# Both banks of layer 0's scores in one softmax operation each, more unread steps, and a new order of steps

### What does this kernel compute?

```python
# layer 0 attention: B=16, S=256, D=128, HEADS=16, DIM_HEAD=64, SEG=64, P=16
h = rmsnorm(x, gamma)
q, k, v = jnp.split(h @ w_qkv, 3, axis=-1)          # folded to windows of SEG
k = jnp.concatenate([pmk, k], axis=3)               # 80 keys a window
v = jnp.concatenate([pmv, v], axis=3)
sim = jnp.einsum('bwhid,bwhjd->bwhij', q, k) * scale
sim = jnp.where((kj < 0) | (qi >= kj), sim, -jnp.inf)
attn = jax.nn.softmax(sim, axis=-1)
out = jnp.einsum('bwhij,bwhjd->bwhid', attn, v)     # then out @ w_out
# layer 0 feed-forward
h = jax.nn.silu(fp4_linear(x, w_gate)) * fp4_linear(x, w_up)
return fp4_linear(h, w_down)
# layer 1 attention: 16 sequences of 256
scores = jnp.einsum('bhqd,bhkd->bhqk', q, k) * scale + bias
attn = jax.nn.softmax(scores, axis=-1)
# layer 1 feed-forward: top 8 of 16 experts, and a shared one
# the whole
x = _layernorm(x + L0_attn(x)); x = _layernorm(x + L0_ffn(x))
x = _layernorm(x + L1_attn(x)); x = _layernorm(x + L1_ffn(x))
```

### Which lines change?

S0: the maxima of all 8 heads and then the shift of all 8 are one operation each over both banks (640 elements a row instead of 320, twice), and the matmuls signal once, after both banks. E0 is one exponential over 640 elements. D0 is one sum over 8 heads and one reciprocal. GpSimd's scaling and the transposes stay by bank. The matmuls of a block wait for the whole shift of the block before, where they waited for one bank. There are eight unread steps (two products of the identity with itself each) instead of five, three of them before the first projection. Layer 1's inverse sums go into `parts`, whose columns beyond 16 are zero, so their transposes take 80 and 72 columns where they took 8. TIMETABLE has a new place for nearly every step.

```diff
-        "rms": (1, 8),
+        "rms": (1, 9),
         "scale": (2, 11),
-        "mem": (9, 22),
-        "turn0": (3, 16),
-        "w0": (0, 4, 5, 6, 13, 19, 20, 45),
-        "qk0": (7, 10, 12, 14, 28, 29, 30, 32, 39, 40, 43, 48, 54, 57, 85, 96),
...
-        "S0": (17, 26, 37, 53, 64, 76, 109, 115),
-        "E0": (27, 31, 44, 61, 70, 83, 112, 123),
-        "D0": (25, 34, 52, 56, 75, 78, 114, 132),
+        "mem": (12, 33),
+        "turn0": (5, 19),
+        "w0": (0, 3, 4, 7, 13, 18, 22, 38),
+        "qk0": (14, 15, 16, 17, 32, 34, 35, 39, 43, 46, 47, 52, 72, 79, 92, 98),
...
+        "S0": (20, 29, 42, 51, 64, 80, 108, 115),
+        "E0": (27, 37, 44, 54, 75, 84, 111, 126),
+        "D0": (26, 40, 49, 57, 77, 86, 114, 131),
...
-        "warm": (15, 18, 59, 130, 148),
+        "warm": (6, 8, 10, 24, 112, 134, 149, 170),
...
-WARMS = 5
+WARMS = 8
...
                 elif kind == "S0":
...
+                    if (older := shifted0.before(step)):
+                        pe.wait_ge(*shifted0.after(older))
                     for par in range(2):
-
-                        if (older := shifted0.before(step)):
-                            pe.wait_ge(*shifted0.after(older, par + 1))
...
-                            if pair + 1 == PAIRS:
-                                mm.then_inc(scores0_full.sem, 1)
+                    mm.then_inc(scores0_full.sem, 1)
...
                     for t in range(QT):
-                        mm = pe.transpose(bank[0:HALF, t * P:(t + 1) * P], inv1[:, s, half, t * HALF:(t + 1) * HALF], ident[:, :])
+                        mm = pe.transpose(bank[0:ROUTED - t * HALF, t * P:(t + 1) * P], parts[:, 2 * s + half, t * HALF:], ident[:, :])
...
                 elif kind == "E0":
                     b = shifted0.number[("S0", *at)] % BUFFERS
-                    for par in range(2):
-                        act.wait_ge(*shifted0.after(("S0", *at), par + 1))
-                        part = e[:, b, par * 4 * KEYS0:(par + 1) * 4 * KEYS0]
-                        act.activation(part, part, ACT.Exp).then_inc(exp0_ready.sem, 1)
+                    act.wait_ge(*shifted0.after(("S0", *at)))
+                    all_heads = e[:, b, 0:HALF * KEYS0]
+                    act.activation(all_heads, all_heads, ACT.Exp).then_inc(exp0_ready.sem, 1)
...
                 elif kind == "S0":
                     b = shifted0.number[step] % BUFFERS
-                    for par in range(2):
-                        sc = scores[:, par, 0:4 * KEYS0].rearrange("p (h k) -> p h k", k=KEYS0)
-                        nm = neg_max[:, b, par * 4:(par + 1) * 4]
-                        dve.wait_ge(*scores0_full.after(step, par + 1))
-                        dve.tensor_reduce(nm, sc, AX, ALU.max, negate=True).then_inc(row_max.sem, 1)
-                        dve.wait_ge(*row_max.after(step, par + 1))
-                        to = e[:, b, par * 4 * KEYS0:(par + 1) * 4 * KEYS0].rearrange("p (h k) -> p h k", k=KEYS0)
-                        dve.tensor_tensor(to, sc, nm.unsqueeze(2).broadcast_to([P, 4, KEYS0]), ALU.add)\
-                           .then_inc(shifted0.sem, 1)
+                    sc = scores[:, :, 0:4 * KEYS0].rearrange("p b (h k) -> p b h k", k=KEYS0)
+                    nm = neg_max[:, b, 0:HALF].rearrange("p (b h) -> p b h", b=2)
+                    dve.wait_ge(*scores0_full.after(step))
+                    dve.tensor_reduce(nm, sc, AX, ALU.max, negate=True).then_inc(row_max.sem, 1)
+                    dve.wait_ge(*row_max.after(step))
+                    to = e[:, b, 0:HALF * KEYS0].rearrange("p (b h k) -> p b h k", b=2, k=KEYS0)
+                    dve.tensor_tensor(to, sc, nm.unsqueeze(3).broadcast_to([P, 2, 4, KEYS0]), ALU.add).then_inc(shifted0.sem, 1)
                 elif kind == "D0":
                     b = shifted0.number[("S0", *at)] % BUFFERS
-                    for par in range(2):
-                        four = slice(par * 4, (par + 1) * 4)
-                        dve.wait_ge(*exp0_ready.after(("E0", *at), par + 1))
-                        part = e[:, b, par * 4 * KEYS0:(par + 1) * 4 * KEYS0].rearrange("p (h k) -> p h k", k=KEYS0)
-                        dve.tensor_reduce(prob_sum[:, b, four], part, AX, ALU.add).then_inc(sums0.sem, 1)
-                        dve.wait_ge(*sums0.after(step, par + 1))
-                        dve.reciprocal(inv_sum[:, b, four], prob_sum[:, b, four]).then_inc(inverse0.sem, 1)
+                    dve.wait_ge(*exp0_ready.after(("E0", *at)))
+                    all_heads = e[:, b, 0:HALF * KEYS0].rearrange("p (h k) -> p h k", k=KEYS0)
+                    dve.tensor_reduce(prob_sum[:, b, :], all_heads, AX, ALU.add).then_inc(sums0.sem, 1)
+                    dve.wait_ge(*sums0.after(step))
+                    dve.reciprocal(inv_sum[:, b, :], prob_sum[:, b, :]).then_inc(inverse0.sem, 1)
...
+                    if step == inverse1.steps[0]:
+                        dve.wait_ge(parts_padded, 1)
+                    dve.reciprocal(parts[:, 2 * s + half, 0:QT * HALF], sums1[:, s, half, :]).then_inc(inverse1.sem, 1)
```

More of the change, by code:

```diff
@@ L151 @@
 TIMETABLE = {
-        "rms": (1, 8),
+        "rms": (1, 9),
         "scale": (2, 11),
-        "mem": (9, 22),
[16 rows of a table removed]
[L171 to L176, removed]
-        "warm": (15, 18, 59, 130, 148),
[L178 to L183, removed]
[15 rows of a table removed]
[L199 to L204, removed]
[8 rows of a table removed]
+        "mem": (12, 33),
[16 rows of a table added]
+        "gate": (117, 118, 201, 202),
+        "upper": (119, 121, 205, 206),
+        "qh": (122, 124, 129, 132, 140, 144, 147, 154, 155, 156, 123, 125, 130, 139, 143, 146, 152, 158, 162, 164,
+         207, 209, 212, 219, 223, 225, 233, 235, 236, 239, 208, 211, 216, 222, 224, 231, 234, 240, 244, 245),
+        "hT": (151, 160, 246, 252),
+        "down": (165, 254),
+        "warm": (6, 8, 10, 24, 112, 134, 149, 170),
+        "norm_ffn0": (167, 261),
+        "line": (30,),
+        "load1": (25, 36, 45, 76, 176, 186),
+        "loadb": (83, 93, 105, 116, 120, 128, 142, 145, 148, 171, 173, 178, 179, 196, 198, 203),
+        "loadr": (187,),
+        "loado": (242,),
[15 rows of a table added]
+        "gates": (309, 393),
+        "route": (310, 313, 315, 317, 388, 389, 391, 392),
+        "combT": (322, 400),
+        "up": (343, 344, 356, 359, 361, 362, 363, 378, 380, 387, 394, 395, 399, 404, 407, 410, 414, 420, 423, 426,
+         434, 436, 442, 445, 453, 458, 459, 462, 467, 473, 477, 485, 487, 496),
+        "mix": (352, 354, 357, 360, 365, 367, 374, 383, 384, 396, 397, 401, 408, 412, 415, 417, 419, 421, 424, 430,
[8 rows of a table added]
 }
@@ L301, in network @@
         ln_eps, std = sb("ln_eps", [P, 1]), sb("std", [P, QT])
-        sums1, inv1 = (sb(x, [P, SEQS, 2, QT * HALF]) for x in ("sums1", "inv1"))
+        sums1 = sb("sums1", [P, SEQS, 2, QT * HALF])
         invT = sb("invT", [HALF, 2, SEQ])
@@ L407, in wait_emptied @@
                 engine.wait_ge(*final.after(("norm_ffn1", step[1])))
-        scores0_full, row_max = marks("scores0_full", ("S0",), 2), marks("row_max", ("S0",), 2)
-        shifted0, exp0_ready = marks("shifted0", ("S0",), 2), marks("exp0_ready", ("E0",), 2)
-        sums0, inverse0, probs0 = (marks(x, ("D0",), 2) for x in ("sums0", "inverse0", "probs0"))
+        scores0_full, row_max = marks("scores0_full", ("S0",)), marks("row_max", ("S0",))
+        shifted0, exp0_ready = marks("shifted0", ("S0",)), marks("exp0_ready", ("E0",))
+        sums0, inverse0 = marks("sums0", ("D0",)), marks("inverse0", ("D0",))
+        probs0 = marks("probs0", ("D0",), 2)
         turned0_full, pT0_ready = marks("turned0_full", ("T0",), 2), marks("pT0_ready", ("T0",), 2)
@@ L1204, in _ @@
                     dve.wait_ge(*exp1_ready.after(("E1", s, half, PAIRS - 1)))
-                    dve.reciprocal(inv1[:, s, half, :], sums1[:, s, half, :]).then_inc(inverse1.sem, 1)
+                    if step == inverse1.steps[0]:
+                        dve.wait_ge(parts_padded, 1)
+                    dve.reciprocal(parts[:, 2 * s + half, 0:QT * HALF], sums1[:, s, half, :]).then_inc(inverse1.sem, 1)
                 elif kind == "N1":
@@ L1400, in _ @@
                     b = shifted0.number[("S0", *at)] % BUFFERS
+                    pool.wait_ge(*inverse0.after(step))
                     for par in range(2):
-                        pool.wait_ge(*inverse0.after(step, par + 1))
                         part = e[:, b, par * 4 * KEYS0:(par + 1) * 4 * KEYS0].rearrange("p (h k) -> p h k", k=KEYS0)
```

### What does the profiler show before the change?

One profiled execution on the slowest core, in us unless ns is written; L12 is line 12 of the kernel. 1 busy time (PEld: TensorE's weight loads), 2 busy tenths in 40 slices (PEclk: granted clock), 3 DMA queues, 4 the chain that ended last, 5 costly groups with the idle time before them and its releaser, 6 DMA issues.

```text
span 199.0 us, 5146 instructions; the slowest of 8 cores (195.7 to 199.0 us)
## 1 busy us (share of the span) xinstructions
PE 186.1 (94%) x1804; PEld 156.2 (78%) x1804; DVE 156.3 (79%) x509; ACT 137.9 (69%) x389; POOL 84.8 (43%) x110
## 2 busy tenths in 40 slices
PE   7699999999899879999999999999999899999991
PEld 6488798898568777686787879768787899989990
DVE  1549999999999589799998669877964888749863
ACT  3366678747896515899978956988997536836752
POOL 1158306993343532200031924530053855747840
PEclk9969999999999999999999999999999999999998
DMA  4899081013931068532052084404394000094100
GB/s 101 193 222 209 33 101 33 22 20 84 206 93 40 10 189 182 113 109 53 3 136 92 24 195 174 158 2 114 61 334 130 13 0 0 3 262 163 31 0 28
DMA packets 13498, 19.56 MB, mean 98 GB/s; under 512 B 1792, under 2 KB 10656, under 8 KB 13472
## 3 DMA queue, kind: packets, MB, share of 16 engines
q1 hardware_dynamic: 13472, 19.23, 39.0%
HBM read 18.37 MB, written 0.85 MB: 97 GB/s over the span
## 4 chain that ended last, share of the span: by engine, by line
PE 40%; DVE 24%; DMA 17%; ACT 12%; issue 4%; SPq 2%; POOL 0%; DVEq 0%; ACTq 0%; POOLq 0%
DMA raw<-in_w_qkv 5%; PE scores L823 4%; PE outs L866 4%; ACT e L1050 4%; PE turned L839 4%; PE shared L766 4%; DMA raw<-in_experts 4%; DVE e L1178 3%; DVE neg_max L1175 3%; DMA v<-comb_scratch 3%; PE shared L631 2%; DVE prob_sum L1186 2%; DMA inverse_scratch<-invT 2%; DMA spread<-inverse_scratch 2%; PE outs L750 2%
## 5 line engine op out<-in xcount | busy, mean ns | idle before, releaser
L1050 ACT ACTIVATE e<-e,neg_max 128x256 f32<-128x256 f32 x64 | 31.8, 501 | 1.5 <-DVE neg_max L1199 1.4
L1434 POOL TENSOR_TENSOR h_lo<-pT,h_hi 128x256 fp32r<-128x256 f32 x31 | 22.4, 740 | 12.4 <-ACT h_hi L1100 12.0
L1199 DVE CUSTOM_DVE_ANT_0 e<-scores,bias 128x256 f32<-128x256 f32 x64 | 23.3, 420 | 5.2 <-PE scores L823 4.7
L631 PE MATMUL shared<-xT_hi,w_hi 128*128 128x256 f32 x64 | 20.6, 321 | 2.4 <-DVE xT_lo L1154 1.2
L1397 POOL TENSOR_TENSOR w_lo<-raw,w_hi 128x512 fp32r<-128x512 f32 x6 | 7.6, 1270 | 26.7 <-ACT w_hi L968 26.7
L633 PE MATMUL shared<-xT_hi,w_lo 128*128 128x256 f32 x64 | 18.8, 293 | 0.0
L632 PE MATMUL shared<-xT_lo,w_hi 128*128 128x256 f32 x64 | 18.7, 293 | 0.0
L1100 ACT ACTIVATE h_hi<-pT 128x256 fp32r<-128x256 f32 x31 | 12.3, 417 | 9.1 <-DVE pT L1347 6.1
L823 PE MATMUL scores<-kT,qT 64*128 64x256 f32 x128 | 18.1, 402 | 0.2 <-DVE neg_max L1199 0.2
L839 PE MATMUL turned<-ident_x,e 128*128 128x128 f32 x128 | 16.9, 275 | 0.2 <-ACT pT L1012 0.2
L1409 POOL TENSOR_TENSOR w_lo<-raw,w_hi 128x384 fp32r<-128x384 f32 x8 | 9.2, 1170 | 17.6 <-ACT w_hi L979 17.6
(11 more groups left out here) (224 smaller groups left out, 564.4 us busy)
## 6 DMA issues: line engine op xcount, KB each, us to landing
bias<-line_scratch SPq DMA_DIRECT2D x16, 192.0 KB, 4.2
raw<-in_w_qkv SPq DMA_DIRECT2D x10, 256.0 KB, 5.9
spread<-inverse_scratch SPq DMA_DIRECT2D x8, 256.0 KB, 4.7
v<-comb_scratch SPq DMA_DIRECT2D x4, 512.0 KB, 6.9
qT<-comb_scratch SPq DMA_DIRECT2D x4, 512.0 KB, 9.9
raw<-in_experts SPq DMA_DIRECT2D x3, 576.0 KB, 5.6
raw<-in_experts SPq DMA_DIRECT2D x2, 768.0 KB, 5.8
w_out<-in_w_out SPq DMA_DIRECT2D x2, 512.0 KB, 4.8
```

The lines of the kernel that those rows point to most:

```text
L631: pe.matmul(out, a_hi[:, a_cols], b_hi[:, b_cols], start=True, stop=False)
L1050: ins = act.activation(part, part, ACT.Exp, bias=neg_max[:, b, c:c + 1], scale=-1.0, accum_out=sums1[:, s, half, of:of + 1])
L1199: dve.tensor_tensor_reduce(e[:, b, c * SEQ:(c + 1) * SEQ], scores[:, par, qt * SEQ:(qt + 1) * SEQ], bias[:, half * HALF + 2 * pair + par, ...
L1434: pool.tensor_tensor(h_lo[:, g % RING, :], h[:, g % 3 * SEQ:(g % 3 + 1) * SEQ], h_hi[:, g % RING, :].bitcast(F32), ALU.subtract).then_inc( ...
```

### How fast was the old version?

| | before |
|---|---|
| time, median of 3 (lowest to highest) | 203.09 us (199.67 to 205.77) |
| profiled execution: its own time / span of the slowest core | 200.75 us / 199.0 us |
| busy: PE, PEld, DVE | 186.1, 156.2, 156.3 us |
| busy: ACT, POOL | 137.9, 84.8 us |
| chain that ended last: PE, DVE, DMA, ACT, issue | 40%, 24%, 17%, 12%, 4% |
| DMA | 19.56 MB, 98 GB/s mean |

### Did it help?

Run time went down by 0.54%.

| | before | after |
|---|---|---|
| time, median of 22 executions | 201.47 us | 199.90 us |
| ratio, 95% interval | | 0.9946 (0.9925 to 0.9966) |
| profiled execution: own time / span of its slowest core | 200.75 / 199.0 us | 199.46 / 197.6 us |
| busy on that core: PE, DVE, ACT, POOL | 186.1, 156.3, 137.9, 84.8 us | 185.5, 154.3, 138.2, 84.7 us |
| slowest core of an execution, mean | 199.10 us | 198.09 us |

The kernel became about half a per cent faster. The ratio and the last three lines leave out executions in which cores of a die ran at a clock near 0.85, or that took over 1.5% longer than the fastest; the lines use 25 of 31 executions of before, timed beside the first four experiments, and 18 of 22 of after. They hold the main finding: the mean core takes as long as before, and only the slowest of the eight became faster.

What follows compares the result with a forecast made beforehand. VectorE was taken to bound the kernel from 15 to 53 us. Merge 3.5 us and clock about 1 us gave 4.5 us, 3.3 kept after losses: from 203.09 to 199.5 us predicted, range 195 to 203.8.

Steps and rivals of the forecast that it cites:

- VectorE sets the pace from 15 to 53 us: Layer 0's softmax stretch: VectorE busy 36.26 of 38 us, the chain of waits running through it almost without a break.
- Half a microsecond a block from the merge: Seven softmax blocks on VectorE: double-width operations save starts and one reciprocal, about 0.5 us a block.
- 3.5 us saved up to 53 us, most of it kept: Merge saving summed up to 53 us, 3.5 us; with the clock gain 4.5 us in all, of which 3.3 kept.
- way to the other side: VectorE and ScalarE wait for each other every block, and reordered loads delay inverse-sum trips: 207.5 us; slower had chance 0.16.
- Full clock at the start, about 1 us: First projections, 9.4 to 13.1 us: three unread steps fill TensorE's idle gap; 1.8 us shorter, about 1 left after waits.
- Part of the gain is lost behind 53 us: Behind 53 us the chain passes through ScalarE and, at 74 us, a 6.7 us weight load, losing part of the gain.

Runs made afterwards that it cites:

- the first four experiments: Against the kernel before: merged softmax alone 1.0058; combine weights sent out sooner 1.0057; late order alone 0.9978; kernel after with softmax by bank 0.9978.

### Why the range held and the sum did not

**The main cause.** The change made the slowest core of eight 1.0 us faster (199.10 to 198.09 us) and the mean core not measurably (197.15 to 197.14 us, where that of before itself differed by 0.26 us between two chips), and the metric is the slowest core. Two parts do it. The three unread steps ahead of the first projection keep TensorE's clock at full speed on cores that lost it before: without them the kernel after takes 200.56 us instead of 199.88, and 47% of its cores, instead of 1%, have a whole-run clock under 0.991. The new order behind layer 0's attention takes away waits for DMA that differ from core to core. In the kernel before, VectorE waited for the combine weights to come back from memory for 1.2 to 1.6 us on the four faster cores and 2.9 to 3.3 us on the four slower ones; with only the late order new, 1.4 us at most, and the slowest core goes from 199.10 to 198.43 us. Neither part is clear of noise in time alone (the late order: 0.9978 of before, 0.9947 to 1.0009). Both together, with the old softmax and the old order of about the first 170 steps, are: 0.9926 of before (0.9890 to 0.9962), 199.81 us, as much as the whole change. The mean core stands still because gains and losses cancel: in the profiled executions it gained 0.2 us at the start, 0.35 us up to layer 0's last down projection and 0.8 us in the stretches with the DMA waits, and lost 0.6 us up to layer 1's last scores and 0.4 us behind the last expert.

**VectorE sets the pace from 15 to 53 us: right, but not all that counts.** VectorE was busy 36.26 of 38 us before and 34.09 after, and on core 0 of both kernels, counted from the first row maxima, 36.30 and 34.91. So 1.4 to 2.2 us came free, and the second layer norm of layer 0 still ends at 46.65 us, exactly as before.

**Half a microsecond a block from the merge: mis-sized.** The forecast took 0.18 us for a reciprocal, 0.08 us each for maxima, shift and sum, and 0.03 us for a hand-over. That makes 0.45 us and 3.2 us over seven blocks; it was rounded up to 0.5 and 3.5. By the starts in the chain a block went from 3.19 to 2.87 us (1.79 and 1.08 us instead of 1.97 and 1.22), so 0.32 us. The reciprocals gave 0.16 us as reckoned (two of 0.18 against one of 0.20) and the shift 0.15, the maxima 0.08, but the sum gave nothing: 0.83 us for 8 heads against 0.40 and 0.38 for 4 and 4.

**3.5 us saved up to 53 us, most of it kept: this is the step that failed.** The prediction kept 3.3 us of 4.5 in all (3.6 by its last line: 203.09 less 3.3 is 199.8, and it gave 199.5); the comparison found 1.1 (0.54%). The merge saves work on VectorE and takes away an overlap. By bank, the exponential of one bank ran under the shift of the other; over both banks the sum waits for all of it, 2.4 us in four waits when only the merge is made. In the kernel after 1.4 us are lost so, and on its slowest core 1.2 us more (0 to 0.7 us on the others) because the new order begins the weight quantisation before its weights have landed. The prediction named the wait of VectorE and ScalarE for each other as its way to the other side, and it did happen: with the merge alone the kernel was 1.0058 of before (1.0022 to 1.0094). In the new order the merge is worth about 0.3 us, no more than the noise (200.18 us by bank, 199.88 merged).

**Full clock at the start, about 1 us: right in mechanism, a little too high.** The forecast read one core at half clock and expected about 1 us from three unread steps in the idle stretch ahead of it. In that profiled execution of before, six cores of eight had a clock of 0.57 to 0.71 between 9 and 13 us; over 25 executions 31% of the cores had a whole-run clock under 0.991 and 14% more stood at 0.991. The others had little to gain. Taking the steps out of the kernel after costs 0.4 us by the ratios and 0.7 us by the mean times. The row that shows it is the granted clock, 0.50 between 11 and 12 us, behind an idle stretch of 1.2 us. The Trainium skill, page "TensorE: Matmul & The Clock Gate", section "What's actually happening", says that the throttled state is the default and that activity releases it. By that rule filling an idle stretch with unread matmuls holds the clock up, and the traces agree: 1.00 from 9 to 13 us on every core with the steps.

**Part of the gain is lost behind 53 us: right, and for more reasons than given.** With the merge alone GpSimd, counted from the first row maxima, began to scale the last block 0.3 us later, as it waits for the inverse sums of both banks, and VectorE began its quantisation 0.4 us sooner; the two met, and the scaling took 3.65 us instead of 1.7. In the kernel after it took 2.4 us. In the kernel after, of 0.7 us gained at the first silu nothing is left at the last scores of layer 1 (143.51 against 143.53 us), where the new order is 0.57 us slower than the old in the mean of the cores and the same on each of them.

**The time.** 199.9 us lies in the range of 195 to 203.8 us and beside the 199.5 us given, but that closeness is luck: the forecast was a drop of 3.6 us from 203.09, over more executions the kernel before takes 201.47 us, and the drop is about 1.1 us. A start that was too high made up for a gain three times too large.

**What stays open.** Which moves in the late order hide the DMA waits at no cost was not separated. Sending the combine weights out 9 places earlier, alone, cut VectorE's wait for them to 0.9 us at most, but TensorE then waited 1.4 us for the routing, and the kernel took 1.0057 of before. The padded inverse sums were not timed alone; the two parts together reach the whole gain without them.

### What carries over to other kernels?

When the metric is the slowest of eight cores, read the spans and the clocks of all cores first: a change can win without shortening the run of the mean core, by removing what differs from core to core, and such a win hides from a sum over one core's chain. Merging two operations of different banks saves their fixed cost and takes away the overlap between the engines that share them; count both before taking the first. An idle TensorE ahead of its first real work can be filled with unread matmuls, and whether that pays is seen in the granted clock of the stretch behind it.

### What did the runs show of the hardware?

- A GpSimd multiply of 128x320 with two tensors in SBUF took 0.72 us while VectorE read scores from PSUM, but 2.65 us while VectorE ran the quantisation (TENSOR_SCALAR and TENSOR_TENSOR of 128x352 from SBUF) with the merge alone, 1.71 us where it met the start of it in the kernel after, and 1.8 us in the kernel before beside a TENSOR_TENSOR of 128x1120 from SBUF. The VectorE operation that came at the end of the 2.65 us (TENSOR_TENSOR, 128x352) took 0.93 us instead of 0.52. The Trainium skill, page "GPSIMD Engine Reference", section "Specifications", says that GpSimd's SBUF interfaces are shared with VectorE, with contention where VectorE works in a 2-port mode or with two SBUF inputs; these times agree.
- Between the first row maxima and layer 0's last down projection, all eight cores of one execution agreed within 0.35 us over 85.75 us in the kernel before. There the cores differ by when they begin and by what they wait for from DMA, hardly by their work.
